# Placing each head's rows of q by SBUF to SBUF transfers, and reading the score matmuls' stationary operand with a step of 8 elements

### Which function is being tuned?

```python
q = (query @ Wq.T + bq) * scaling
k = query @ Wk.T + bk
v = query @ Wv.T + bv
...
q = q * cos + _rotate_half(q) * sin
k = k * cos + _rotate_half(k) * sin
scores = jnp.einsum('bqd,bkd->bqk', q, k)
w = jax.nn.softmax(scores.astype(jnp.float32), axis=-1).astype(query.dtype)
attn = jnp.einsum('bqk,bkd->bqd', w, v)
```

### Which lines change?

The masking multiplies are gone. Qx is cleared once by a memset on VectorE, and in each stage eight transfers issued from SyncE, one per head, copy the head's 16 partitions from QT to Qx. QT and Qx are laid out so that a run of 128 float16 (16 tokens x 8 positions, 256 bytes) is contiguous on both sides; the stationary operand of one position is then read with a step of 8 elements. The stores of h2 and x2 on SyncE's queue are put between the transfers in a new order. The tokens' order in KT is as before.

```diff
-        QT = sb("QT", [P, 2, SPS, T], F16)
+        QT = sb("QT", [P, 2, TPS, T, SPT], F16)
...
-        Qx = sb("Qx", [P, 2, SPS, H, T], F16)
+        Qx = sb("Qx", [P, 2, TPS, H, T, SPT], F16)
...
+            def place_q(k):
+                sp.wait_ge(q_lo, k + 1)
+                wait_freed(sp, scores_done, k)
+                for head in range(H):
+                    rows = slice(head * HD, (head + 1) * HD)
+                    sp.dma_start(Qx[rows, :, :, head, :, :], QT[rows, :, :, :, :]).then_inc(qx_in, 16)
...
+            sp.wait_ge(qx_cleared, 1)
+            place_q(0)
+            place_q(1)
+            store_h2(0)
+            place_q(2)
+            store_x2(0)
+            store_h2(1)
+            place_q(3)
+            store_x2(1)
...
-                wait_freed(act, qx_ready, k * Q_PAIRS)
-                act.activation(QT[:, 0, :, :], bank[QB][:, :].rearrange("p (t s) -> p s t", t=T),
+                wait_freed(act, qx_in, k * QX_PLACED)
+                act.activation(QT[:, 0, :, :, :], bank[QB][:, :].rearrange("p (t i s) -> p i t s", t=T, s=SPT),
                                ACT.Copy).then_inc(q_hi, 1)
-
-            def mask_q(k, pair):
-                act.wait_ge(q_lo, k + 1)
-                wait_freed(act, scores_done, k)
-                for g in (2 * pair, 2 * pair + 1):
-                    ins = act.activation(Qx[:, :, :, g, :], QT[:, :, :, :], ACT.Copy, scale=group[:, g:g + 1])
-                ins.then_inc(qx_ready, 1)
...
             def scores(p):
                 pe.wait_ge(k_lo, p.k + 1)
-                pe.wait_ge(qx_ready, (p.k + 1) * Q_PAIRS)
+                pe.wait_ge(qx_in, (p.k + 1) * QX_PLACED)
                 wait_freed(pe, attnT_lo, p.k)
                 for s in range(p.at.start, p.at.stop):
                     ins = product(p.scores_bank[:, s * T:(s + 1) * T],
-                                  [Qx[:, part, s, :, :].rearrange("p g t -> p (g t)") for part in range(2)],
+                                  [Qx[:, part, s // SPT, :, :, s % SPT].rearrange("p g t -> p (g t)") for part in range(2)],
                                   [KT[part][:, s, :] for part in range(2)])
...
             embed(0, 0)
+            dve.memset(Qx[:, :, :, :, :, :], 0.0).then_inc(qx_cleared, 1)
             stats_h(0)
...
-            mask_q(0, 0)
-            mask_q(0, 2)
             embed(1, 2)
             take_k(0)
-            mask_q(0, 3)
```

More of the change, by code:

```diff
@@ L238, in lm_layer @@
         q_hi, k_hi, v_hi, q_lo, k_lo, v_lo = (sem(n) for n in ("q_hi", "k_hi", "v_hi", "q_lo", "k_lo", "v_lo"))
-        qx_ready = sem("qx_ready")
+        qx_cleared, qx_in = sem("qx_cleared"), sem("qx_in")
         scores_done, shifted, probs_ready = sem("scores_done"), sem("shifted"), sem("probs_ready")
@@ L264, in lm_layer @@
             sem("gate_ready"), sem("split_done"), sem("out_stored"), sem("off_ready"))
-        Q_PAIRS, P_PAIRS = H // 2, SPT // 2
+        P_PAIRS = SPT // 2
+        QX_PLACED = 16 * H
         EXP_PIECES, X2S_PIECES = 4, 8
@@ L305, in _, with store_h2 @@
             sp.dma_start(exp_sb[:, :, :], experts).then_inc(exp_in, 16)
-            for k in range(SUPER):
+            def place_q(k):
[4 more added lines that the diff above has]
+                    sp.dma_start(Qx[rows, :, :, head, :, :], QT[rows, :, :, :, :]).then_inc(qx_in, 16)
+            def store_h2(k):
                 rows = slice(k * TPS * P, (k + 1) * TPS * P)
@@ L311, in _, with store_x2 @@
                 sp.dma_start(h2_dram[rows, :].rearrange("(i p) d -> p i d", p=P), h2[:, :, :]).then_inc(h2_stored, 16)
+            def store_x2(k):
+                rows = slice(k * TPS * P, (k + 1) * TPS * P)
                 sp.wait_ge(x2_ready, 2 * (k + 1))
                 sp.dma_start(x2_dram[rows, :].rearrange("(i p) d -> p i d", p=P), x2[:, :, :]).then_inc(x2_stored, 16)
+            sp.wait_ge(qx_cleared, 1)
[7 more added lines that the diff above has]
+            store_x2(1)
+            for k in range(2, SUPER):
+                store_h2(k)
+                store_x2(k)
             sp.wait_ge(x2_stored, 16 * SUPER)
@@ L491, in _ @@
             take_k(0)
-            mask_q(0, 1)
             embed(1, 3)
@@ L505, in _ @@
             embed(2, 1)
-            mask_q(1, 2)
             embed(2, 3)
@@ L522, in _ @@
             guess_rstd(ln_h2, 0)
-            mask_q(2, 1)
             embed(3, 2)
@@ L541, in _ @@
             guess_rstd(ln_h2, 1)
-            mask_q(3, 3)
             apply_h2(1, 1)
@@ L1098, in take_q @@
             def take_q(k):
[L1099 to L1107, removed]
+                wait_freed(dve, qx_in, k * QX_PLACED)
+                low(QT[:, 1, :, :, :], bank[QB][:, :].rearrange("p (t i s) -> p i t s", t=T, s=SPT), QT[:, 0, :, :, :],
+                    q_hi, k + 1, q_lo)
             def take_k(k):
@@ L1226, in _ @@
             take_q(1)
-            mask_q(1, 3)
             embed(2, 2)
@@ L1230, in _ @@
             normalise(PARTS[0])
-            mask_q(1, 0)
-            mask_q(1, 1)
             take_attnT(PARTS[0])
@@ L1250, in _ @@
             refine_h2(0)
-            mask_q(2, 3)
             normalise(PARTS[1])
-            mask_q(2, 0)
-            mask_q(2, 2)
             take_attnT(PARTS[1])
@@ L1271, in _ @@
             take_q(3)
-            mask_q(3, 0)
             refine_h2(1)
@@ L1275, in _ @@
             take_k(3)
-            mask_q(3, 1)
             take_attnT(PARTS[2])
-            mask_q(3, 2)
             take_x2T(1)
```

### What did one profiled run look like?

The page is one execution under the profiler, slowest core; times in us unless marked ns, Lnnn a source line. Parts: engine busy times, 40 slices in busy tenths (PEclk is TensorE's granted clock), DMA queues, the critical chain, the costliest instruction groups (busy, mean ns, idle before and its releaser), DMA issues.

```text
span 160.2 us, 4386 instructions
## 1 busy us (share of the span) xinstructions
PE 107.8 (67%) x1786; PEld 91.5 (57%) x1786; DVE 108.8 (68%) x349; ACT 75.9 (47%) x144; POOL 52.5 (33%) x58
## 2 busy tenths in 40 slices
PE   0059378099758999899898769569076665169930
PEld 0015167079648999689786658367055553159920
DVE  2785800626487989899878989998725355874690
ACT  3157021332855955799655991743414100027840
POOL 3777777777777778620000000000000000000030
PEclk9999999759985899999959857955855555558995
DMA  3851111121112122220202002102249100000027
GB/s 102 280 159 49 51 49 51 49 53 49 53 49 53 49 53 53 71 62 4 68 4 65 4 4 85 50 0 66 71 115 427 47 0 0 0 0 4 4 68 196
DMA packets 9284, 10.49 MB, mean 65 GB/s; under 512 B 1392, under 2 KB 7792, under 8 KB 9008
## 3 DMA queue, kind: packets, MB, share of 16 engines
q1 hardware_dynamic: 7728, 7.11, 14.1%
q0 software_dynamic: 1536, 3.10, 7.3%
HBM read 7.11 MB, written 3.15 MB: 64 GB/s over the span
## 4 chain that ended last, share of the span: by engine, by line
PE 47%; DVE 28%; ACT 12%; issue 8%; DMA 1%; DVEq 0%; SPq 0%
PE bank L648 6%; PE bank L608 5%; PE bank L609 5%; PE bank L610 4%; DVE Px L1138 4%; PE bank L875 3%; PE bank L884 3%; PE bank L668 2%; PE bank L910 2%; PE bank L656 2%; ACT embT L370 2%; PE bank L636 2%; PE bank L614 2%; PE bank L744 2%; ACT Qx L416 2%
## 5 line engine op out<-in xcount | busy, mean ns | idle before, releaser
L344 POOL DMA_INDIRECT emb<-emb,idx_all x48 | 48.7, 1014 | 17.2 <-issue 13.4
L361 POOL TENSOR_TENSOR res<-res,h2s 128x512 f32<-128x512 f32 x1 | 1.3, 1256 | 85.4 <-ACT res L599 85.4
L648 PE MATMUL bank<-w_sb,embT 128*128 128x128 f32 x96 | 15.8, 310 | 5.2 <-DVE embT L1088 2.8
L648 PEld LDWEIGHTS bank<-w_sb,embT 128*128 128x128 f32 x96 | 13.9, 217 | 7.2 <-DVE embT L1088 3.6
L608 PE MATMUL bank<-V_hi,Px 128*128 128x17 f16 x128 | 10.7, 173 | 3.5 <-DVE Px L1138 3.5
L608 PEld LDWEIGHTS bank<-V_hi,Px 128*128 128x128 f16 x128 | 10.1, 99 | 4.0 <-DVE Px L1138 4.0
L1046 DVE BATCH_NORM_STATS2 ln_h_stats<-h 128x6 f32<-128x128 f32 x16 | 3.5, 279 | 11.4 <-ACT h L374 11.4
L575 ACT ACTIVATE xg<-bank 128x512 f16<-128x512 f32 x4 | 2.4, 597 | 18.5 <-PE bank L910 18.5
L1138 DVE TENSOR_SCALAR Px<-PT,of_slot 128x1024 f16<-128x1024 f16 (+1 forms) x30 | 10.9, 435 | 0.1
L370 ACT ACTIVATE embT<-bank 128x384 f32<-128x384 f32 x11 | 5.1, 485 | 11.6 <-PE bank L636 11.6
L610 PE MATMUL bank<-V_hi,Px 128*128 128x17 f16 x128 | 10.6, 172 | 0.0
(11 more groups left out here) (202 smaller groups left out, 358.9 us busy)
## 6 DMA issues: line engine op xcount, KB each, us to landing
h_scratch<-h SPq DMA_DIRECT2D x4, 256.0 KB, 2.3
x_scratch<-x SPq DMA_DIRECT2D x4, 256.0 KB, 2.3
x2s<-x_scratch SPq DMA_DIRECT2D x1, 1024.0 KB, 4.7
h2s<-h_scratch SPq DMA_DIRECT2D x1, 1024.0 KB, 6.8
out<-res SPq DMA_DIRECT2D x4, 256.0 KB, 2.8
emb<-emb,idx_all POOLq DMA_INDIRECT x48, 2.6
exp_sb<-experts SPq DMA_DIRECT2D x1, 512.0 KB, 6.2
w_sb<-weights SPq DMA_DIRECT2D x1, 454.0 KB, 3.1
```

The costliest lines, as they stand in the source:

```text
L344: pool.indirect_dma_start(emb[:, k % 2, i, n, :], None, tables[n], bass.IndirectOffsetOnAxis(ap=idx_all[:, tile, n:n + 1], axis=0), bounds ...
L648: ins = pe.matmul(bank[HX][:, i * D:(i + 1) * D], embT[:, i, n * D:(n + 1) * D], w_sb[:, W_PROJ + n * D:W_PROJ + (n + 1) * D], start=False ...
```

### How fast was the old version?

| | us |
|---|---|
| median of 2 runs | 162.88 (162.68 to 163.09) |
| profiled execution, its own time | 162.03 |
| its span | 160.2 |
| TensorE matmuls busy | 107.8 (67%) |
| VectorE busy | 108.8 (68%) |
| ScalarE busy | 75.9 (47%) |
| GpSimd busy | 52.5 (33%) |

### What was predicted before the run?

It took TensorE as busiest from 36 to 98 us, with ScalarE and VectorE taking turns as last wait. 162.9 - 5.8 (masks) + 1.0 (transfers) + 1.4 (strided load) = 159.5 us, range 156.5 to 168.

### Faster or slower?

The edit cost 13.5% of the run time.

The changed kernel takes 185.0 us (184.28 to 185.71) against 162.88 us before; the ratio is 1.1355, with a 95% interval of 1.127 to 1.144. It is slower by 22 us. The span of its profiled execution is 183.5 us. Times given here are medians of all executions of a kernel; ratios and their intervals use only the executions that were not in a slower state of the chip, so the two can differ by up to one per cent.

What follows compares the result with a forecast made beforehand.

Steps and rivals of the forecast that it cites:

- eight transfers: Small transfers added per stage: estimated 4 us from q's low half to the last landing, 1 us taken back in all.
- the stepped load: Strided weight load of the score matmuls' 128 columns, the open term: charged 1.4 us in all.
- a gain that did not come: Masks off the path: 1.3 us in stage 0, 0.5 in stage 1, 2.0 each in stages 2 and 3, together 5.8.
- the strongest way to the other side: Score weight loads take 52 instead of 26 ns, adding 10 us, end about 167; slower by over 2% had chance 0.35.
- a mild slowing: Extra time fetching the score matmuls' 128 strided columns, charged at 1.4 us in all.
- The rival: Load of 384 score matmuls takes twice as long, adding 10 us, end about 167; slower by over 2%: 0.35.
- TensorE bounds this stretch: From 36 to 98 us TensorE is the busiest engine, so extra time fetching score columns shows at once.
- the memset is free: Clearing Qx falls in VectorE's idle 9.05 us ahead of the first statistics and costs nothing.
- little would be won in stage 1: TensorE is nearly full in stage 1, so removing the masks there wins only 0.5 us.

### Why was the prediction wrong?

The prediction was 159.5 us with a range of 156.5 to 168 us, faster as the likeliest case. The kernel took 185.0 us, against 162.88 before. Three steps of the prediction failed: it charged almost nothing for the stepped load, too little for eight transfers, and counted a gain that did not come.

**The main cause is the weight load with a step of 8 elements.** With that step alone, and the masks still in place, the kernel took 177.7 us, 14.6 us above the kernel before. With the step alone undone in the changed kernel, it took 168.35 us in place of 185.0. The score matmuls show it directly: 96 of them take 5.9 us where they took 2.56, or 62 ns each where it was 27, in four stages. Over the four stages that is 13.4 of the 14.6 us.

The prediction named this as the strongest way to the other side, with 52 ns per matmul and an end at 167 us, but its sum charged only 1.4 us "for a mild slowing". Nothing in the trace supported the mild size: a matmul and its load of 128 columns follow the one before within 27 ns there, and no row read from it had a load with such a step. In the changed kernel the loads are busy for 5.86 of the 5.92 us of such a stretch, so nothing hides them. That was the step that failed first, mis-sized by ten times. The rival too was short, 10 us for what measured 14.6. Its end was also added up wrongly: 162.9 - 5.8 + 1.0 + 10 is 168.1 us and not 167, just outside the range that was given. The Trainium skill, page "SBUF — State Buffer", in its note on 16-byte cachelines, says that an access which crosses to a new line pays a penalty and that at least two hits per line are needed for full bandwidth. The runs agree in direction: steps of 2 and 4 bytes took 2.56 and 2.55 us per 96 matmuls, 8 bytes 3.34 and 16 bytes 6.04. They differ in the detail: 8 bytes still hit each line twice and already cost 1.3 times.

**The second cause is the row of eight issues per stage.** The prediction put 4 us between q's low half, the last piece of q to be written, and the last landing. It was 7.5 us in stage 2 of the changed kernel, of which 5.3 are seven issues one after the other on SyncE and 2.1 the last transfer itself. The prediction took the 2.3 us in which a single 256 KB store landed, which left 1.7 us for the short runs and all eight issues together. One transfer of the same 256 KB landed in 4.3 us as the median (in the kernel with adjacent reads), so its 4 us fit one transfer and not eight. With one transfer per stage of the same bytes in the same 256-byte runs, and the step of 8 kept, the kernel took 176.3 us in place of 185.0. With adjacent elements read, eight transfers per stage in place of the masks took 168.35 us, 5.2 us more than the kernel before, where the prediction's 1.0 us of cost and 5.8 us of gain would have made it 4.8 us faster. One transfer in place of the eight, with adjacent elements read, took 162.63 us, so there the eight cost 5.7 us.

**The gain did not come.** The prediction took 5.8 us off the path, because in stages 0, 2 and 3 ScalarE's masks stood directly ahead of a copy or of the x2 rows that TensorE then needs. With adjacent reads and one transfer per stage, so with both costs taken out and no masks, the kernel took 162.63 us, a ratio of 1.0048 (1.0003 to 1.0092) to the one before. The prediction expected the scores of stages 0, 2 and 3 about 4 us after q's low half once the masks were gone, where it read 5 to 6 us before. It was 6.0, 5.9 and 6.4 us before, and 6.0, 5.6 and 6.2 us in that kernel, so the masks held the scores up by almost nothing. What they held up was also held up by TensorE, as stage 0 shows: there ScalarE now waits for the transpose in place of multiplying, and the copy begins at 42.94 us where it began at 42.05. That the masks stand directly ahead of a copy says what came last, not by how much. Which wait took the place of the masks in stages 2 and 3, where the prediction expected 2.0 us each, stays open.

**What was right:** that TensorE bounds this stretch, so that extra time in the score matmuls shows at once; and that the memset is free (3.47 us, with 5.50 us of idle time left behind it). That little would be won in stage 1 says nothing, as little was won in all.

The sum now: 14.6 us for the step and 5.2 for the transfers less the masks is 19.8 us, and the change cost 22.1. The remaining 2.3 us appear when both are in place: the eight transfers cost 5.7 us without the step and 8.7 us with it (185.0 against 176.3). The trace shows where such time lies. TensorE's matmuls outside the scores are busy for 97.4 us before, 101.5 with the step alone, 99.0 with the eight transfers and adjacent reads, and 105.8 with both, 2.7 us more than the two increases together; transposes that took 272 to 296 ns at a granted clock of 0.97 to 1.00 take 421 to 443 ns at 0.50. That this is the remainder is not shown: each figure is a difference of medians of executions that spread over one to four us, and no run holds the clock.

### What carries over to other kernels?

Read the stationary operand with at most 4 bytes between columns when the matmuls are short (here 16 moving columns): a layout that makes long runs for a transfer but puts a step of 16 bytes into the weight load pays 35 ns in every matmul. When transfers stand on the path, count them before their bytes: each took 0.6 us of the issuing queue, at 32 KB as at 256 KB, while the bytes still counted in the landing, 2.1 us for the last 32 KB and 4.3 us for 256 KB in one. Before work is moved off an engine that stands on the chain, look at what the next instruction would wait for second; here it was TensorE in the stage that was traced, and 32 instructions fewer were worth nothing that the runs show.

### What did the runs show of the hardware that was not expected?

The time of a short matmul with its load did not follow the granted clock. With the step of 8 the changed kernel's 96 matmuls took 5.92, 5.93 and 5.92 us at a mean clock of 0.52, 0.56 and 0.89 of 2.4 GHz. With adjacent elements, 17-column matmuls of the kernel before took 28 ns each both in a stretch at 0.50 (85 in 2.42 us) and in one at a mean of 0.90 (96 in 2.72 us). So the 2.3 times slower load is not a matter of the two clock levels (1.2 and 2.4 GHz).

The step does go with a lower clock elsewhere: the mean granted clock of the profiled execution was 0.795 before, 0.785 with the step undone in the changed kernel, 0.764 with the step alone and 0.737 with the whole change. Executions of one kernel differ in it as well: 0.795 to 0.825 in most of those before, 0.743 to 0.764 with the step alone, and 0.737 and 0.764 in the two of the changed kernel. Longer matmuls did follow the clock: the transposes of the softmax weights took 272 to 296 ns at 0.97 to 1.00 and 421 to 443 at 0.50, and TensorE's busy time outside the scores was 105.8 us in the changed kernel where it was 97.4 before. How much of the 22 us that makes was not tried.

Among the issues of q's transfers most took 0.60 us, but in three stages one took 1.3 to 1.7 us. The runs do not show why.
